# Key stacks sent chunk by chunk, chunk 3 normalized on VectorE, and a new order of the front and of GpSimd's last splits

## The chip, the cores and the metric

One Trainium2 chip, all 8 cores, one launch. Each core computes 256 of the 2048 tokens and gets the whole sequence, rotated so that its own tokens come first. The time is device microseconds of the slowest core; the cores don't talk to each other.

## The reference

A pre-norm transformer layer in float32 on x (1, 2048, 128), with 16 heads of 8 columns:

```
x = x + attn(layernorm(x))          # scores = q k / 8**0.5 + gate_i * sum_k p_k(i,j) * bias_hk
x = x + moe(layernorm(x))           # router with top 2 of 8 experts, gated GELU, F = 512
```

The relation probabilities p_k(i, j) are a softmax over three classes of li[i] + lj[j] + rel_b for every pair of tokens, so a core makes them for 256 x 2048 pairs.

## The kernel before, in words

The kernel is written in engine queues with semaphores by hand; the order in the text of an engine's block is the order of its queue.

**Front.** The sequence has four chunks (c) of 512 tokens. Per chunk VectorE takes statistics, ScalarE and VectorE the root, then the four tiles of 128 tokens are normalized (`normalize`: two on VectorE, L913, two on ScalarE, L671), TensorE transposes them (`tokens`, L1294), ScalarE copies them into xT (L676), TensorE makes keys (`keys`, L1299). A key is kept as the sum of two half precision parts: ScalarE makes the high part kh (L680), VectorE the low part kl (`low_keys`, L921, semaphore kl). The own queries (L1318) get the same (ScalarE qum L687, VectorE qud L963) and GpSimd spreads them into tiles qb (`queries`, L581). SyncE copies the key parts from SBUF to SBUF into kst (`stack_keys`, L372), three row blocks for each of two sides, by halves of the sequence: 12 transfers of 128 KB.

TensorE makes for each chunk three rows of logits (`logits(c, r)`, L1329; r = 0, 1, 2), ScalarE four exponentials from them for each of two token tiles (`relation_exps(c, t)`, L698), VectorE (tile 0) and GpSimd (tile 1) add them up (`sums`, L973 and L975, L557 and L559), and ScalarE makes a probability from each sum by a logarithm and an exponential (L707, L713). The high and low half precision parts of the probabilities (L718, L566) are written to DRAM and read back in stacks (`write_parts` L382, `read_stack` L392 and L397) by SyncE. In between TensorE makes 32 products of queries and keys (`maxima`, L1345, in three banks) and VectorE the maximum of each (L980). VectorE gathers these into a shift (`shift`, L1003), which TensorE transposes (L1379) before the score steps. Before the last maxima and these transposes it runs products without use (`keep_busy`, L1369).

**Score steps.** 64 steps (4 units of 64 queries by 16 key tiles): biases (L1393), products (L1436), exponential (L796), product with the values (L1481). Maxima of the later units run beside them (L993). Steps 8 and 12 wait for the stacks of the second half of the sequence, the second of them for its last quarter.

**Hidden tiles.** 64 tiles n = (token tile t, expert e, ft): `up` (L1550), GELU (L849), gating (L1185), `down` (L1564), sum (L1198). Routing of the second token tile runs beside the first 32: VectorE makes a first guess of a root (L168), GpSimd improves it in 12 small steps (`improve_root_beside`, L187 to L193), first for the layer norm (semaphore rs1; VectorE then normalizes, L1058, at n = 13, and TensorE transposes the tile at n = 15), then for the router's norm (hrs1; VectorE goes on with it at n = 25, L1088). GpSimd also splits the up-weights of each expert into two half precision parts (`split_w1(e)`, L637, L640, L643), from a raw buffer that SyncE loads (`load_w1`, L432) once the split two experts before is done. The first 32 tiles need these parts, expert by expert; `load_w2` (L441) brings the down-weights in four pieces.

Of the kernel before, what the change touches and what calls it, by code (L numbers as in the profile page):

```python
# [18 lines left out]
ALU = mybir.AluOpType  # L19
# [129 lines left out]

ROOT_GUESS = 0x5F3759DF
# [47 lines left out]
def layer(nc, sb, sem, g):  # L200
# [4 lines left out]
    with ExitStack() as ctx:  # L205
# [71 lines left out]
        names = ["first", "later", "bn", "rs", "xn", "xn_act", "tr", "xt", "kc", "kh", "kl", "units", "w_small", "w_q",  # L277
                 "w_nat", "w_rel", "q_ps", "qum", "qud", "qb", "nat_ps", "nat", "turn", "gexp", "w_top", "gate", "gparts", "zero_a", "a_out", "a_in",
                 "v_ps", "v", "v_ones", "b_ps", "ex", "add0", "add1", "add_last", "sum0", "sum1", "sum_last", "ln", "prob", "hi", "lo",
# [8 lines left out]
        for half in range(HALVES):  # L288
            s[f"k_in{half}"] = sem(f"a_k_in{half}", ctx)
            for w in range(P // UQ):  # L290
                for v in range(SIDES):
                    s[f"st_in{half}{w}{v}"] = sem(f"a_st_in{half}{w}{v}", ctx)
                    if half:
                        s[f"st_late{half}{w}{v}"] = sem(f"a_st_late{half}{w}{v}", ctx)
        for w in range(P // UQ):
            s[f"p_out{w}"] = sem(f"a_p_out{w}", ctx)
        for t in range(QT):
            for name in ("ag", "rs", "h", "hrs", "hg", "r", "w"):
                s[f"{name}{t}"] = sem(f"e_{name}{t}", ctx)
        K_INS = 16 * 3 * SIDES  # L300
        UB = UQ // IB // SIDES
# [55 lines left out]
        with nc.Block() as block:  # L357

            @block.sync
            def _(sp):  # L360
# [4 lines left out]

                def stack_keys(half):

                    sp.wait_ge(s["kl"], 2 * (half + 1))
                    here = slice(half * CW, (half + 1) * CW)
                    for first, part in ((0, kh), (LOW_QUERIES, kh), (LOW_KEYS, kl)):  # L370
                        for v in range(SIDES):
                            sp.dma_start(kst[v * SIDE + first:v * SIDE + first + PIECE, :, here],  # L372
                                         part[v * SIDE:(v + 1) * SIDE, here]).then_inc(s[f"k_in{half}"], 16)

# [28 lines left out]

                sp.wait_ge(s["units"], 1)
                stack_keys(0)
                sp.wait_ge(s["gparts"], 2 * QT)
                for z in range(2):
                    sp.dma_start(a_dram[z].rearrange("(t p) a h -> p t (a h)", p=P),
                                 gparts[:, z].rearrange("p t r n h -> p t (r n h)")).then_inc(s["a_out"], 16)
                stack_keys(1)  # L410

# [8 lines left out]
                def load_w1(e):  # L420
                    if e == 0:
                        sp.wait_ge(s["xn"], FC * ON_DVE)
                        sp.wait_ge(s["xn_act"], FC * (CT - ON_DVE))
                    elif e == 1:
                        sp.wait_ge(s["kc"], FC)
                        sp.wait_ge(s["v_ps"], FC)
                        sp.wait_ge(s["b_ps"], 3 * FC)
                    else:
                        sp.wait_ge(s["w_lo"], W1_PIECES * (e - 1))
                    for half in range(2):  # L430
                        here = slice(half * F, (half + 1) * F)
                        sp.dma_start(w1raw[e % 2][:, here], w1[e, :, here]).then_inc(s[f"w1_in{e % 2}{half}"], 16)  # L432
                    sp.wait_ge(s[f"w1_in{e % 2}0"], 16 * (e // 2 + 1))
# [12 lines left out]
                write_parts(0, 0, 1)  # L446
                for half in range(HALVES):
                    sp.wait_ge(s[f"k_in{half}"], K_INS)
                stack_landed(0, 0, 0)
# [40 lines left out]
                load_w2(0)  # L490
                load_w1(6)
                load_w2(1)
                load_w1(7)
                load_w2(2)
# [7 lines left out]
            def _(pool):  # L502
# [149 lines left out]
                pool.wait_ge(s["lo"], place(1, 1) + 2)  # L652
                for e in range(1, E - 1):
                    split_w1(e)
                improve_root_beside(nc, pool, s["rs1"], g, QT - 1)
                split_w1(E - 1)
                improve_root_beside(nc, pool, s["hrs1"], g, QT - 1)

            @block.scalar
            def _(act):  # L660
# [21 lines left out]
                def high_queries():  # L682

                    act.wait_ge(s["w_q"], 4)
                    for gr in range(GROUPS):
                        act.wait_ge(s["q_ps"], gr // 2 * 2 + 2)
                        nc.scalar.activation(qum[:, gr, :], banks[OWN_QUERIES[gr // 2]][:, gr % 2 * OWN:(gr % 2 + 1) * OWN],  # L687
                                             ACT.Identity, bias=bqm[:, gr:gr + 1], scale=C("qmask")).then_inc(s["qum"], 1)
# [58 lines left out]
                tokens(2)  # L747
                normalize(3)
                high_queries()
# [35 lines left out]
                top_columns(0)  # L785
                relation_exps(3, 0)
                for step in (logarithm, probability):
                    for r in range(2):
                        step(0, 1, r, QUARTERS[0])
                relation_exps(3, 1)  # L790

# [101 lines left out]
            def _(dve):  # L893
# [13 lines left out]
                def normalize(c):  # L907
                    tiles = slice(CT * c, CT * (c + 1))
                    dve.wait_ge(s["rs"], ROOT_STEPS * c + 6)
                    nc.vector.scalar_tensor_tensor(offset[:, tiles], mv[:, tiles, 0], -1.0, rstd[:, tiles], ALU.mult,  # L910
                                                   ALU.mult).then_inc(s["rs"], 1)
                    for t in range(CT * c, CT * c + ON_DVE):
                        nc.vector.tensor_scalar(xn[:, t, :], xs[:, t, :], mv[:, t, 0:1], rstd[:, t:t + 1],  # L913
                                                ALU.subtract, ALU.mult).then_inc(s["xn"], 1)
# [44 lines left out]


                for gr in range(GROUPS):
                    dve.wait_ge(s["qum"], gr // 2 * 2 + 2)
                    nc.vector.scalar_tensor_tensor(qud[:, gr, :], banks[OWN_QUERIES[gr // 2]][:, gr % 2 * OWN:(gr % 2 + 1) * OWN],  # L963
                                                   bqs[:, gr:gr + 1], qum[:, gr, :], ALU.add,
                                                   ALU.subtract).then_inc(s["qud"], 1)
# [11 lines left out]
                def maxima(lo, hi):  # L977
                    for m in range(lo, min(hi, MAXS)):
                        dve.wait_ge(s["mxs"], m + 1)
                        nc.vector.reduce_max(mx[:, m:m + 1], max_banks[m % len(max_banks)], AX_X).then_inc(s["mxused"], 1)  # L980
# [208 lines left out]
                def gather(to):  # L1189
# [6 lines left out]
                    else:  # L1196
                        dve.wait_ge(s["acc"], to)
                    nc.vector.scalar_tensor_tensor(xs[:, t, :], banks[SUM_BANK][:, 0:P], down_wts[:, t, e:e + 1], xs[:, t, :],  # L1198
                                                   ALU.mult, ALU.add).then_inc(s["acc"], 1)

                sums(0)
                low_keys(2)
                maxima(0, 2)
                low_keys(3)
                maxima(2, 4)
                sums(1)
# [70 lines left out]
            def _(pe):  # L1277
# [7 lines left out]
                def tokens(c):  # L1285
                    for t in range(CT * c, CT * (c + 1)):
                        i = t - CT * c
                        if i < ON_DVE:
                            pe.wait_ge(s["xn"], ON_DVE * c + i + 1)
                        else:  # L1290
                            pe.wait_ge(s["xn_act"], (CT - ON_DVE) * c + i - ON_DVE + 1)
                        if c >= 2 and t == CT * c:
                            pe.wait_ge(s["xt"], c - 1)
                        ins = nc.tensor.transpose(banks[TRANSPOSED[c % 2]][:, t % CT * P:(t % CT + 1) * P], xn[:, t, :], C("ident"))  # L1294
                    ins.then_inc(s["tr"], 1)
# [52 lines left out]
                def maxima(lo, hi):  # L1348

                    for m in range(lo, hi):  # L1350
                        if m == 0:
                            pe.wait_ge(s["qb"], 1)
                        if m == THIRD:
                            pe.wait_ge(s["kl"], 3)
                        if m >= len(max_banks):
                            pe.wait_ge(s["mxused"], m - len(max_banks) + 1)
                        max_product(0, m, max_banks[m % len(max_banks)])
# [231 lines left out]
                keys(3)  # L1589
                logits(1, 0)  # L1590
                logits(1, 1)
                pe.wait_ge(s["kl"], 2)
                pe.wait_ge(s["k_in0"], K_INS)
                maxima(0, 2)
                logits(1, 2)
                maxima(2, 5)
                logits(2, 0)
# [8 lines left out]
                logits(3, 0)  # L1606
                pe.wait_ge(s["k_in1"], K_INS)
                maxima(13, 17)
# [230 lines left out]
```

## Time and profile before

| | |
|---|---|
| time, median of 2 runs | 207.7 us (206.96 to 208.44) |
| the profiled execution's own time | 205.85 us |
| its span, slowest core (core 2) | 204.1 us |
| spans of the 8 cores | 200.6 to 204.1 us |
| busy: TensorE, VectorE, ScalarE, GpSimd | 91%, 74%, 73%, 55% |

The profile is of one execution. Its span runs from the first to the last instruction of a core. Busy shares are means over the three stages above, which have different limits. In timelines "x2" after a row says that two instructions were merged, and the duration is that of both; the bracket gives the idle time before and what ended it. PE is TensorE, PEld its weight load, DVE VectorE, ACT ScalarE, POOL GpSimd, SP SyncE.

### The profile page before, as it was taken

The numbers are of one execution on the slowest core, as the hardware profiler recorded it, in microseconds if no ns is written. First come the engines' busy times: TensorE is split into PE (matmuls) and PEld (weight loads), VectorE is DVE, ScalarE is ACT, GpSimd is POOL, SyncE is SP. The second block draws the span as 40 slices with busy tenths as digits, with TensorE's granted clock in tenths as the row PEclk, the third lists the DMA queues.
The fourth block names the chain that finished last, engine by engine and source line by source line (L and its number), as shares of the span: only waits on it lengthen the run. The fifth ranks groups of instructions, "written<-read, shape, count | busy, mean of one in ns | idle before, by whom it ended". The sixth has DMA issues, their size and how long they took to land.

```text
span 204.1 us, 8179 instructions; the slowest of 8 cores (200.6 to 204.1 us)
## 1 busy us (share of the span) xinstructions
PE 186.7 (91%) x3437; PEld 133.9 (66%) x3437; DVE 150.8 (74%) x386; ACT 149.9 (73%) x260; POOL 111.5 (55%) x184
## 2 busy tenths in 40 slices
PE   8699787889769999999999999999999999899994
PEld 8676223244337777576676767766666798899994
DVE  0598499998587989888799989736254778677673
ACT  2078999998797799998668776698879555554661
POOL 8943256599998808969000027596799449400000
PEclk9999999999988999999999999999999999999999
DMA  5900929435673266344554752654476440000000
GB/s 121 263 22 14 139 17 135 29 77 130 157 187 99 55 157 205 86 106 128 133 114 128 165 179 61 200 135 123 114 208 175 140 108 3 3 0 16 2 3 13
DMA packets 17429, 21.18 MB, mean 104 GB/s; under 512 B 3504, under 2 KB 11184, under 8 KB 16944
## 3 DMA queue, kind: packets, MB, share of 16 engines
q1 hardware_dynamic: 17248, 20.19, 40.4%
q10 hardware_dynamic: 144, 0.47, 1.1%
q8 instruction: 27, 0.44, 0.9%
q14 instruction: 10, 0.08, 0.1%
HBM read 14.69 MB, written 4.39 MB: 93 GB/s over the span
## 4 chain that ended last, share of the span: by engine, by line
PE 55%; DVE 14%; ACT 7%; issue 6%; DMA 5%; POOL 5%; SPq 3%; POOLq 0%; DVEq 0%; ACTq 0%
PE psO L1481 13%; PE psS L1393 8%; DVE mx L993 8%; PE psS L1436 7%; PE psM L1564 5%; DMA kst<-pst 5%; PE psS L1550 4%; PE psM L1345 4%; SPq L372 3%; PE psS L1329 2%; ACT xn L796 2%; DVE mx L980 2%; POOL prob L643 1%; PE psM L1550 1%; ACT ex L698 1%
## 5 line engine op out<-in xcount | busy, mean ns | idle before, releaser
L796 ACT ACTIVATE xn<-psS 128x1024 f32<-128x1024 f32 x64 | 65.2, 1023 | 17.3 <-PE psS L1393 16.5
L993 DVE TENSOR_REDUCE mx<-psM 128x1 f32<-128x512 f32 x92 | 58.7, 683 | 8.3 <-PE psM L1345 7.4
L1345 PE MATMUL psM<-kst,qb 64*128 64x512 f16 x114 | 42.2, 387 | 4.8 <-DVE mx L980 2.1
L1481 PE MATMUL psO<-xn,V 128*17 128x128 f32 x1024 | 41.7, 278 | 0.6 <-issue 0.6
L1436 PE MATMUL psS<-qb,kst 64*128 64x128 f16 x512 | 36.2, 218 | 0.2 <-ACT qb L780 0.2
L1393 PE MATMUL psS<-acur,pst 48*128 48x64 f16 x768 | 30.6, 192 | 0.6 <-ACT xn L796 0.5
L1481 PEld LDWEIGHTS psO<-xn,V 128*17 128x17 f32 x1024 | 22.9, 97 | 9.1 <-issue 3.5
L1393 PEld LDWEIGHTS psS<-acur,pst 48*128 48x128 f16 x768 | 21.1, 95 | 11.2 <-issue 8.8
L1436 PEld LDWEIGHTS psS<-qb,kst 64*128 64x128 f16 x512 | 24.5, 95 | 0.5 <-ACT qb L780 0.3
L849 ACT ACTIVATE G<-psS,b1s 128x128 f32<-128x128 f32 x43 | 15.5, 367 | 11.1 <-PE psS L1550 6.3
L1564 PE MATMUL psM<-pst,hid 128*128 128x128 f32 x128 | 21.1, 289 | 0.8 <-DVE xs L1198 0.5
L1550 PE MATMUL psS<-xp,prob 128*128 128x128 f16 x258 | 20.2, 219 | 0.1
L1345 PEld LDWEIGHTS psM<-kst,qb 64*128 64x128 f16 x114 | 10.5, 94 | 14.2 <-DVE mx L980 6.4
L1185 DVE SCALAR_TENSOR_TENSOR hid<-psS,b1s,G 128x128 f32<-128x128 f32 x43 | 14.6, 348 | 6.3 <-ACT G L849 5.3
L637 POOL TENSOR_SCALAR xT<-xT 128x256 f32<-128x256 f32 x16 | 6.1, 403 | 24.0 <-DMA xT<-w 24.0
L566 POOL TENSOR_TENSOR pp<-prob,pp 128x512 f16<-128x512 f32 (+1 forms) x7 | 16.8, 2413 | 3.7 <-ACT pp L718 3.3
L1564 PEld LDWEIGHTS psM<-pst,hid 128*128 128x128 f32 x128 | 16.7, 191 | 1.6 <-issue 1.1
L1550 PEld LDWEIGHTS psS<-xp,prob 128*128 128x128 f16 x258 | 16.7, 98 | 1.1 <-issue 0.6
L557 POOL TENSOR_TENSOR prob<-prob,ex 128x1024 f32<-128x1024 f32 x6 | 14.1, 2351 | 5.6 <-ACT ex L698 5.5
L980 DVE TENSOR_REDUCE mx<-psM 128x1 f32<-128x512 f32 x22 | 14.6, 684 | 1.3 <-PE psM L1345 0.6
L1329 PE MATMUL psS<-xT,dJb 128*128 128x512 f32 x24 | 13.1, 627 | 1.5 <-DMA kst<-pst 1.5
L849 ACT ACTIVATE G<-psO,b1s 128x128 f32<-128x128 f32 x21 | 7.7, 366 | 6.1 <-DVE hid L1185 4.2
(210 smaller groups left out, 333.6 us busy)
## 6 DMA issues: line engine op xcount, KB each, us to landing
p_parts<-pp SPq DMA_DIRECT2D x7, 512.0 KB, 4.5
pst<-p_parts SPq DMA_DIRECT2D x10, 256.0 KB, 3.5
xs<-w SPq DMA_DIRECT2D x8, 256.0 KB, 3.5
xT<-w SPq DMA_DIRECT2D x8, 256.0 KB, 3.9
pst<-w SPq DMA_DIRECT2D x4, 512.0 KB, 4.5
pst<-p_parts SPq DMA_DIRECT2D x14, 128.0 KB, 3.0
kst<-pst SPq DMA_DIRECT2D x12, 128.0 KB, 4.5
xs<-x SPq DMA_DIRECT2D x4, 256.0 KB, 7.5
```

The source lines that it names most:

```text
L566: nc.gpsimd.tensor_tensor(a[:, first:end, 1, cols], prob[:, t, c, first:end, cols], a[:, first:end, 0, cols], ALU.subtract).then_inc(s["lo ...
L796: nc.scalar.activation(ET[:, k % 2, :], psS[:, k % 2, :], ACT.Exp).then_inc(s["exps"], 1)
L849: nc.scalar.activation(G[:, n % PACE, :], banks[X2_BANKS[n % PACE]][:, 0:P], ACT.Gelu_apprx_tanh, bias=b1s[:, e, FT + ft:FT + ft + 1], sca ...
L980: nc.vector.reduce_max(mx[:, m:m + 1], max_banks[m % len(max_banks)], AX_X).then_inc(s["mxused"], 1)
L993: nc.vector.reduce_max(mx[:, job.m:job.m + 1], max_banks[job.bank], AX_X).then_inc(s["mxused"], 1)
L1329: nc.tensor.matmul(banks[row % 4], dJb[:, r, :], xT[:, cols(c)], start=True, stop=True).then_inc(s["b_ps"], 1)
L1345: nc.tensor.matmul(out, qb[side, n, gr].rearrange("p z i -> p (z i)"), kst[side, gr, cols(c)], start=True, stop=True).then_inc(s["mxs"], 1)
L1393: return nc.tensor.matmul(score_bank(k, v).rearrange("p (h i) -> p h i", h=HPS)[:, :, at:at + IB], stacks[t, c][side, b, jj * P:(jj + 1) * P],
L1436: ins = nc.tensor.matmul(score_bank(k, v)[:, gr * P:(gr + 1) * P], kst[side, gr, j * P:(j + 1) * P], qb[side, n, gr].rearrange("p z i -> p ...
L1481: ins = nc.tensor.matmul(psO[32 * r:32 * r + VW, a * P:(a + 1) * P], V[:, j, at, :], ET[:, k % 2, at * P:(at + 1) * P], start=j == 0 and a ...
L1550: ins = nc.tensor.matmul(banks[bank][:, 0:P], w1p[:, e, wpart, here], xp[:, xpart, t, :], start=k == 0, stop=k == 2)
L1564: ins = nc.tensor.matmul(banks[SUM_BANK][:, 0:P], hid[:, to % 2, ft, :], w2s[:, e, ft, :], start=ft == 0, stop=ft == FT - 1)
```

## The change

- SyncE stacks the keys by chunk: 24 transfers of 64 KB, each group of six after its own low part (kl at least c + 1), two groups before and two after the write of the gate parts. TensorE waits for a chunk's keys at that chunk's first maximum (every eighth), no longer at maxima 0 and 13.
- Chunk 3 is normalized by VectorE alone (four tiles). VectorE also makes qum for the last two of four query groups, after all query products; ScalarE makes the first two.
- TensorE: maxima 0 and 1 go ahead of logits (1, 1), maximum 2 ahead of logits (1, 2). VectorE: maxima 0 and 1 go ahead of its first sums, and low keys 3 comes behind maximum 2.
- ScalarE: the exponentials of chunk 3, tile 1 go ahead of the first quarter's logarithms and probabilities.
- SyncE loads up-weights 7 ahead of the second piece of the down-weights. GpSimd splits all experts first and then improves both roots.

```diff
+def on_dve(c):
+    return CT if c == FC - 1 else ON_DVE
...
-                def stack_keys(half):
-                    sp.wait_ge(s["kl"], 2 * (half + 1))
-                    here = slice(half * CW, (half + 1) * CW)
+                def stack_keys(c):
+                    sp.wait_ge(s["kl"], c + 1)
+                    here = cols(c)
                     for first, part in ((0, kh), (LOW_QUERIES, kh), (LOW_KEYS, kl)):
...
                 stack_keys(0)
+                stack_keys(1)
                 sp.wait_ge(s["gparts"], 2 * QT)
...
-                stack_keys(1)
+                stack_keys(2)
+                stack_keys(3)
...
                 load_w1(6)
+                load_w1(7)
                 load_w2(1)
-                load_w1(7)
...
                 pool.wait_ge(s["lo"], place(1, 1) + 2)
-                for e in range(1, E - 1):
+                for e in range(1, E):
                     split_w1(e)
-                improve_root_beside(nc, pool, s["rs1"], g, QT - 1)
-                split_w1(E - 1)
-                improve_root_beside(nc, pool, s["hrs1"], g, QT - 1)
+                for roots in ("rs1", "hrs1"):
+                    improve_root_beside(nc, pool, s[roots], g, QT - 1)
...
-                    for gr in range(GROUPS):
+                    for gr in range(GROUPS // 2):
                         act.wait_ge(s["q_ps"], gr // 2 * 2 + 2)
...
                 tokens(2)
-                normalize(3)
                 high_queries()
...
                 relation_exps(3, 0)
+                relation_exps(3, 1)
                 for step in (logarithm, probability):
                     for r in range(2):
                         step(0, 1, r, QUARTERS[0])
-                relation_exps(3, 1)
...
-                    for t in range(CT * c, CT * c + ON_DVE):
+                    for t in range(CT * c, CT * c + on_dve(c)):
...
+                dve.wait_ge(s["w_q"], 4)
+                dve.wait_ge(s["q_ps"], GROUPS)
+                for gr in range(GROUPS // 2, GROUPS):
+                    nc.vector.tensor_scalar(qum[:, gr, :], banks[OWN_QUERIES[gr // 2]][:, gr % 2 * OWN:(gr % 2 + 1) * OWN],
+                                            C("qmask"), bqm[:, gr:gr + 1], ALU.mult, ALU.add).then_inc(s["qum_dve"], 1)
...
+                maxima(0, 2)
                 sums(0)
                 low_keys(2)
-                maxima(0, 2)
+                maxima(2, 3)
                 low_keys(3)
-                maxima(2, 4)
+                maxima(3, 4)
                 sums(1)
...
+                        if m % (SIDES * GROUPS) == 0:
+                            pe.wait_ge(s[f"k_in{m // (SIDES * GROUPS)}"], K_INS)
...
                 logits(1, 0)
+                maxima(0, 2)
                 logits(1, 1)
-                pe.wait_ge(s["kl"], 2)
-                pe.wait_ge(s["k_in0"], K_INS)
-                maxima(0, 2)
+                maxima(2, 3)
                 logits(1, 2)
-                maxima(2, 5)
+                maxima(3, 5)
...
                 logits(3, 0)
-                pe.wait_ge(s["k_in1"], K_INS)
                 maxima(13, 17)
```

## Rows read from the trace of the kernel before

**Rows 1.** Table of cores: span in us, mean granted TensorE clock
```profile
core 1: 203.6 us, clock 0.983
core 2: 204.1 us, clock 0.992
...
core 6: 203.9 us, clock 0.991
```

**Rows 2.** Chain that ended last; a stretch (busy PE PEld DVE ACT POOL, clock, DMA, GB/s)
```profile
54.05 0.44 PE psX L1379 x4
...
58.00:60.00 2.00, 1.30 (x27) 1.00 (x27) 1.99 (x4) 2.00 (x4) 2.00 (x2) 0.88 0.90 200
```

**Rows 3.** Core 2, timeline 8 to 26 us: start, us, engine, line, operation, idle before
```profile
19.36 0.59 DVE L913 TENSOR_SCALAR xn<-xs,mv,rstd 128x128 f32<-128x128 f32 x2
...
20.26 1.91 ACT L687 ACTIVATE qum<-psM,bqm,cst 128x256 f16<-128x256 f32 x4
...
21.29 1.78 DVE L963 SCALAR_TENSOR_TENSOR qud<-psM,bqs,qum 128x256 f16<-128x256 f32 x4 [1.33 <-ACT qum L687]
...
22.05 0.58 ACT L676 COPY xT<-psO 128x512 f32<-128x512 f32 x1
...
22.69 1.12 PE L1299 MATMUL psO<-xT,cst 128*128 128x512 f32 x2 [0.24 <-ACT xT L676]
...
24.99 1.23 DVE L973 TENSOR_TENSOR prob<-prob,ex 128x1024 f32<-128x1024 f32 x1 [1.92 <-ACT ex L698]
```

**Rows 4.** Core 2, timeline 24 to 54 us
```profile
26.86 0.74 DVE L921 SCALAR_TENSOR_TENSOR pst<-psX,cst,pst 128x512 f16<-128x512 f32 x1
...
27.85 1.29 DVE L980 TENSOR_REDUCE mx<-psM 128x1 f32<-128x512 f32 x2 [0.25 <-PE psM L1345]
...
28.22 1.36 ACT L698 ACTIVATE prob<-psS,turn 128x512 f32<-128x512 f32 x2
...
33.23 2.00 ACT L707 ACTIVATE prob<-prob 128x1024 f32<-128x1024 f32 x2 [0.19 <-DVE prob L975]
...
39.26 0.69 DVE L980 TENSOR_REDUCE mx<-psM 128x1 f32<-128x512 f32 x1 [0.30 <-PE psX L1345]
...
52.47 0.44 DVE L1003 TENSOR_REDUCE shpad<-mx 64x8 f32<-64x32 f32 x2
```

**Rows 5.** Key stacks on core 2: SyncE's issues, time to landing, one stretch
```profile
18.82 3.88 SPq L372 DMA_DIRECT2D kst<-pst  x6
...
DMA to landing us min/median/max: 3.4/4.5/5.8
...
22.00:23.00 1.00, 0.76 (x3) 0.30 (x2) 0.97 (x3) 1.00 (x3) 0.00 (x0) 1.00 1.05 121
```

**Rows 6.** Core 2, timeline of SyncE and TensorE, 75 and 76 us
```profile
75.46 1.23 SPq L432 DMA_DIRECT2D xs<-w  x2
...
75.94 0.28 PE L1393 MATMUL psS<-acur,pst 48*128 48x64 f16 x4
```

**Rows 7.** Timeline of GpSimd: core 6, then core 2, then core 1
```profile
164.81 0.19 POOL L187 TENSOR_TENSOR newton<-rstd 128x1 f32<-128x1 f32 x1 [0.99 <-DVE rstd L168]
...
167.96 1.51 POOL L637 TENSOR_SCALAR xT<-xT 128x256 f32<-128x256 f32 x4
...
170.87 2.55 POOL L643 TENSOR_TENSOR prob<-xT,prob 128x256 f16<-128x256 f32 x4
...
164.95 0.19 POOL L187 TENSOR_TENSOR newton<-rstd 128x1 f32<-128x1 f32 x1 [4.47 <-DVE rstd L168]
...
164.42 0.19 POOL L187 TENSOR_TENSOR newton<-rstd 128x1 f32<-128x1 f32 x1 [3.29 <-DVE rstd L168]
```

**Rows 8.** The stops: VectorE on core 6, VectorE and TensorE on core 2
```profile
168.04 0.41 DVE L1058 TENSOR_SCALAR xn<-xs,mv,rstd 128x128 f32<-128x128 f32 x1 [0.27 <-POOL rstd L193]
...
176.74 0.32 DVE L1088 TENSOR_SCALAR hr<-hr,mv,rstd 128x64 f32<-128x64 f32 x1 [0.96 <-POOL rstd L193]
...
177.90 0.34 PE L1550 MATMUL psM<-xp,prob 128*128 128x128 f16 x3 [0.64 <-DVE hid L1185]
```

More of the change, by code:

```diff
@@ L277, in layer @@
         names = ["first", "later", "bn", "rs", "xn", "xn_act", "tr", "xt", "kc", "kh", "kl", "units", "w_small", "w_q",
-                 "w_nat", "w_rel", "q_ps", "qum", "qud", "qb", "nat_ps", "nat", "turn", "gexp", "w_top", "gate", "gparts", "zero_a", "a_out", "a_in",
+                 "w_nat", "w_rel", "q_ps", "qum", "qum_dve", "qud", "qb", "nat_ps", "nat", "turn", "gexp", "w_top", "gate", "gparts", "zero_a", "a_out", "a_in",
                  "v_ps", "v", "v_ones", "b_ps", "ex", "add0", "add1", "add_last", "sum0", "sum1", "sum_last", "ln", "prob", "hi", "lo",
@@ L288, in layer @@
         for half in range(HALVES):
-            s[f"k_in{half}"] = sem(f"a_k_in{half}", ctx)
             for w in range(P // UQ):
@@ L299, in layer @@
                 s[f"{name}{t}"] = sem(f"e_{name}{t}", ctx)
+        for c in range(FC):
+            s[f"k_in{c}"] = sem(f"a_k_in{c}", ctx)
         K_INS = 16 * 3 * SIDES
@@ L372, in stack_keys @@
                             sp.dma_start(kst[v * SIDE + first:v * SIDE + first + PIECE, :, here],
-                                         part[v * SIDE:(v + 1) * SIDE, here]).then_inc(s[f"k_in{half}"], 16)
+                                         part[v * SIDE:(v + 1) * SIDE, here]).then_inc(s[f"k_in{c}"], 16)
                 def parts_made(t, c, cols=WHOLE):
@@ L421, in load_w1 @@
                     if e == 0:
-                        sp.wait_ge(s["xn"], FC * ON_DVE)
-                        sp.wait_ge(s["xn_act"], FC * (CT - ON_DVE))
+                        sp.wait_ge(s["xn"], FC * ON_DVE + CT - ON_DVE)
+                        sp.wait_ge(s["xn_act"], (FC - 1) * (CT - ON_DVE))
                     elif e == 1:
@@ L446, in _ @@
                 write_parts(0, 0, 1)
-                for half in range(HALVES):
-                    sp.wait_ge(s[f"k_in{half}"], K_INS)
+                for c in range(FC):
+                    sp.wait_ge(s[f"k_in{c}"], K_INS)
                 stack_landed(0, 0, 0)
@@ L958, in _ @@
                         variance_with_eps(nc, s["rs"], LN_EPS, g, tiles)
+                dve.wait_ge(s["w_q"], 4)
[3 more added lines that the diff above has]
+                                            C("qmask"), bqm[:, gr:gr + 1], ALU.mult, ALU.add).then_inc(s["qum_dve"], 1)
                 for gr in range(GROUPS):
-                    dve.wait_ge(s["qum"], gr // 2 * 2 + 2)
+                    if gr < GROUPS // 2:
+                        dve.wait_ge(s["qum"], GROUPS // 2)
+                    else:
+                        dve.wait_ge(s["qum_dve"], gr - GROUPS // 2 + 1)
                     nc.vector.scalar_tensor_tensor(qud[:, gr, :], banks[OWN_QUERIES[gr // 2]][:, gr % 2 * OWN:(gr % 2 + 1) * OWN],
@@ L1287, in tokens @@
                         i = t - CT * c
-                        if i < ON_DVE:
+                        if i < on_dve(c):
                             pe.wait_ge(s["xn"], ON_DVE * c + i + 1)
```

## The prediction

> **What bounds the kernel now.** I read the table of cores first: the slowest sets the time. It is core 2, and core 6 is 0.2 us below it [rows 1]. Core 2's span is 204.1 us and its execution took 205.85 us, so 1.75 us lie outside the span; that execution is 1.85 us below the 207.7 us median of the runs shown. So I work out a difference on the profiled execution and put it on 207.7.
>
> Then I read the chain of waits. Its front part (0 to 55 us) ends with ScalarE's last relation exponential, three keep-busy products and the shift transposes behind them at 54.05 [rows 2]. VectorE had the shift ready at 52.91 (52.47 + 0.44) [rows 4], so ScalarE ends last, and VectorE's 32 maxima are a step behind it. From 55 to 156 us TensorE runs the 64 score steps nearly without a gap. From 156 us come 64 hidden tiles; there the view of waits shows two stops behind GpSimd, which improves the roots of the second token tile between its weight splits [rows 7, 8]. The change touches the front and this last part, so I take the two apart, and between them the SyncE queue, which carries one long chain of writes and reads of the probability parts.
>
> **ScalarE's relief.** ScalarE loses two normalizations, which it does before it starts the queries at 20.26, and two of four query activations (about 0.9 of 1.91 us) [rows 3]. VectorE gains two normalizations, 0.29 us apart (0.59 for two): it has chunk 3 normalized at 19.36 + 1.18 = 20.54, just after ScalarE was done with it before. All four query products were there when it began at 20.26; the first two are there about 1 us sooner. So it does its two query parts from 19.3 on and copies the transposed chunk at about 20.95 rather than 22.05: a gain of 1.1 us there. VectorE's two new query operations are not in the trace in this form. Lower bound: the 128x128 normalization's 0.29 us pitch; upper bound: the 128x256 subtraction from the same banks, 0.445 us pitch (1.78 us for four) [rows 3]. I take the upper, as size and source are the same: VectorE ends the queries at 20.54 + 0.9 + 1.78 = 23.2, where it was at 23.07, and GpSimd's first query tile follows 1 us behind, at about 24.3 instead of 24.2. Nothing is gained or lost there.
>
> **Key stacks by chunk.** SyncE issues six transfers in 3.88 us, 0.64 us each [rows 5]. Now the first chunk waits for one low part only (0.7 us, and a wait of 0.2 before the second), so it starts at 17.8 rather than 18.82, and its last transfer is issued at 21.05. The shortest time to landing is 3.4 us [rows 5]; with half the bytes I take 3.2, so chunk 0 stands at about 24.25. The twelve added issues cost 12 x 0.64 = 7.7 us of SyncE time. Behind the stacks stand the reads of the gate parts (through at about 38.7) and then the first write of probability parts. That waits for ScalarE's six operations of 1 us from 33.2 on and GpSimd's low parts behind them [rows 4], so not before 40: nothing, and up to 1 us if issues take a quarter longer.
> How the DMA engines take 1 KB pieces the trace of before doesn't show. While the first stacks were under way the engines were full (share 1.05) at 121 GB/s [rows 5]: 128 KB in 1.06 us. If that limit is in bytes, 64 KB take 0.53 us, less than an issue, and the 24.25 holds. If it is in pieces, 64 KB take 1.06 us too and chunk 0 stands at about 26.4. I take the first, and keep the second for the range.
> The Trainium skill speaks against smaller transfers ("DMA: Bandwidth & Descriptors", Bandwidth: "Transfers under 64 KB are descriptor-dominated", with 0.95 us for 64 KB), and for them in the same section, since it puts the penalty on HBM only. By its 0.95 us chunk 0 would stand at about 25.9, by its other sentence at 24.25.
>
> **The new order of the front.** TensorE's last key product began at 22.69 after a wait of 0.24 us for ScalarE's copy [rows 3]; that wait is gone and the transposes are 0.2 us later, so it begins at 22.5. The logits (1, 0) behind it take as long as it, 0.9 each. So TensorE reaches the first two maxima at about 24.35, with query tile and keys there at the same moment; VectorE took them at 27.85 before [rows 4]. But VectorE now takes them ahead of its sums. It starts them at 24.8, where before it started the sums at 24.99 [rows 3]. Maxima 0 and 1 cost 1.25 us, the sums 1.9 (24.99 to 26.86), the low part 0.7 [rows 3, 4]: low part 2 is done at about 28.7. TensorE's third maximum waits for just this low part, and behind it now stand the logits (1, 2), which before went out ahead of it. So they come at 29.1 to 30.1, while ScalarE wants them at 20.95 + 0.57 for the copy + 2 x 0.6 for high keys + 10 exponentials at 0.57 (28.22 to 29.36 for two) [rows 4] = 28.4: it waits 1.7 us, and its gain is gone. Its chunk-1 exponentials end near 33.6, VectorE's second sums too (33.55), and the probabilities of the first half begin at 33.65 rather than 33.23 [rows 4]: **0.4 us later**.
> Then the last four exponentials go ahead of the quarter's four logarithms and probabilities (2 us: each is half of an operation of 1 us [rows 4]). ScalarE is out of the way by about 51.5, and VectorE ends last: with the stop ahead of maximum 13 gone (0.3 us) [rows 4] its shift comes at 52.91 + 0.43 - 0.3 = 53.05. The shift transposes stand at 53.3 rather than 54.05, so TensorE's loop starts **0.75 us earlier**.
> That can't be kept. The parts are written 0.4 us later and pass through SyncE; I take half of it, 0.2, as left, since one of the writes on the way waits for GpSimd and not for the queue (bounds 0 and 0.4). The last quarter of unit 0 lands when SyncE moves on, at 75.46 before, while TensorE wants it at 75.94 [rows 6]. Slack 0.5 us: with +0.2 on the one side the loop can be no more than 0.3 us early from there. Front, net: -0.3 us on TensorE (bounds -0.75 to +1.8), +0.2 us on the SyncE chain that feeds the weight loads (bounds 0 to +2.3).
>
> **The last part.** Before: GpSimd ends split 6, waits for the root's guess, improves it in 12 steps (on core 6 164.81 to 167.96, 3.2 us), and only then splits the last weights (167.96 to 170.87 + 2.55, 5.4 us) [rows 7]. That made the second root late: VectorE stood 0.96 us for it, TensorE 0.64 us behind that [rows 8]. Now split 7 goes first. It is used from tile 28 on, the root from tile 13 on, and now the root waits for it. How late the root gets is 5.4 us less what GpSimd stood idle before it: 4.47 on core 2 and 3.29 on core 1, but 0.99 on core 6 [rows 7]. So it is 0.95, 2.1 and 4.4 us late. VectorE had no slack there, it already waited 0.27 us for this root [rows 8], and TensorE's transpose two tiles on stands in its queue ahead of all further tiles; I allow 0.15 us of slack. The stop at the second root goes, as it then starts at its guess: -0.64. Net: core 2 +0.2, core 1 +1.3, **core 6 4.4 - 0.15 - 0.64 = +3.6 us**.
> Weight transfer 7 goes ahead of the second down-weight transfer on SyncE. The latter is issued some 6 us later, and each one behind it follows; by the order of use each has still 3 us. Nothing, unless a landing takes over 7 us.
>
> **The sum.** Core 6 goes from 203.9 to 203.9 + 3.6 + 0.2 = 207.7, core 1 (203.6) to about 205.1, core 2 to 204.5. The slowest core goes from 204.1 to 207.7, +3.6 us: the profiled execution would take 209.4. How late GpSimd is depends on transfers, core by core, so another execution has another worst core; without a core like 6 it is +1.0. I take +2.6, between the two: 207.7 + 2.6 = **210.3 us**.
>
> **Rivals.** (1) *The splits are early enough.* If in most executions every core's GpSimd stands 5 us or more before the root, as core 2 nearly does, the root isn't late, the 0.64 us is won and the front gives -0.3 to -0.75: 206.3 to 206.8. Decides from an idle time of 5.4 us on the slowest cores. For it: core 2, the slowest, is near; against it: core 6 and core 1. Chance 0.27.
> (2) *The stacks are bound by pieces.* Chunk 0 at 26.4 puts VectorE's whole front 2.1 us back; sums, parts and the SyncE chain with it, and with this chain the splits: 210.3 + 2.1 = 212.4. For it: full engines at 121 GB/s have some cost, and nothing shows it to go by bytes. Against it: nothing shows it to go by pieces. Chance 0.13.
> (3) *The clock.* Core 2's mean is 0.992 [rows 1]: 0.008 x 204 = 1.7 us lost at the lower of two levels, in a stretch that begins before 60 us (0.88 granted over 58 to 60), where TensorE was busy for only 1.3 of 2 us [rows 2]. The new order makes a second sparse stretch near 27 us. A second fall would add about 1.7 us (212.0), none at all would take 1.7 off (208.6). Chance 0.08.
> (4) The relief of ScalarE arrives whole (the chunk-1 logits are not held up): front -1.1, the last part as forecast: 208.9; it lies in the forecast's own range and takes 0.1 of its chance.
>
> **How the numbers follow.** Forecast (208.2 to 212) 0.52. The range takes in (1) and most of (2): 206.2 to 212.5. A difference under about 2%, 4.2 us, is what a measurement of this kernel can't tell from none. Faster by over 2% (under 203.5) needs the clock and (1) together: 0.04. Slower (over 211.9): (2), a second fall, and the upper end of the forecast: 0.2. Within: 0.76.
>
> **What would show it.** Right: key transfers of 64 KB landing about 3.2 us after issue; first maximum near 24.8; ScalarE standing 1 to 2 us for the logits in chunk 1; ScalarE's last relation exponential 1 to 2 us ahead of VectorE's shift; VectorE standing 1 us and more for the first root on most cores, over 3 us on one, and none or little for the second; TensorE idle at its token transpose. Wrong: no wait for the first root on any core; or key transfers 1 us apart in landing; or a loop that starts over 0.5 us later.

## The result, and where the time went

The changed kernel takes 211.8 us (median of 11 runs, 209.2 to 218.7), the kernel before 208.8 beside it (10 runs): ratio 1.0152, 95% interval [1.0081, 1.0223]. I had said 210.3 against 207.7. So the size is near, and it lies in the range, but the parts it was made of are not: the front, which was to be 0.3 us cheaper, costs about 2.6 (experiment 1), and the last part, which was to cost most of the 2.6 us that I added, costs 0.5 to 2.0 in the medians. Ratios here compare the fast runs of both kernels, which leaves out many of a kernel's own long runs, while medians take all runs, so I give both. A third figure is the middle core: the median of the eight spans of a run, then the median of these over all runs. One late core doesn't move it. It is 205.8 us for the changed kernel and 203.8 to 204.0 for the kernel before, beside the experiments.

The table of cores after, to be read beside [rows 1]: the span in us and the mean granted clock. The profile is of an execution of 214.1 us. All eight cores lost clock, and core 7, the slowest, is a case of its own.

```profile
core 2: 206.7 us, clock 0.975
core 3: 205.9 us, clock 0.983
...
core 6: 205.6 us, clock 0.975
core 7: 212.3 us, clock 0.959
```

The timeline of core 2 after (start, us, engine, line, operation, in brackets the idle time and what ended it). It answers to [rows 3] and [rows 4].

```profile
19.58 1.10 DVE L921 TENSOR_SCALAR xn<-xs,mv,rstd 128x128 f32<-128x128 f32 x4
20.61 0.98 DVE L972 TENSOR_SCALAR qum<-psM,cst,bqm 128x256 f16<-128x256 f32 x2
21.11 0.59 ACT L685 COPY xT<-psO 128x512 f32<-128x512 f32 x1 [0.38 <-PE psO L1311]
21.52 1.64 DVE L979 SCALAR_TENSOR_TENSOR qud<-psM,bqs,qum 128x256 f16<-128x256 f32 x4
24.75 0.39 PE L1362 MATMUL psM<-kst,qb 64*128 64x512 f16 x2 [0.25 <-DMA kst<-pst]
25.16 1.29 DVE L996 TENSOR_REDUCE mx<-psM 128x1 f32<-128x512 f32 x2 [2.01 <-PE psM L1362]
26.37 1.22 DVE L989 TENSOR_TENSOR prob<-prob,ex 128x1024 f32<-128x1024 f32 x1
26.99 2.80 POOL L567 TENSOR_TENSOR prob<-prob,ex 128x1024 f32<-128x1024 f32 x1 [2.71 <-ACT ex L707]
27.62 2.72 DVE L991 TENSOR_SCALAR prob<-prob 128x1024 f32<-128x1024 f32 x1
30.26 0.74 DVE L929 SCALAR_TENSOR_TENSOR pst<-psX,cst,pst 128x512 f16<-128x512 f32 x1
31.05 0.60 PE L1362 MATMUL psX<-kst,qb 64*128 64x512 f16 x1 [4.70 <-DVE pst L929]
31.59 2.07 PE L1346 MATMUL psS<-xT,dJb 128*128 128x512 f32 x2
33.70 1.27 ACT L707 ACTIVATE ex<-psS,turn 128x512 f32<-128x512 f32 x2 [5.05 <-PE psS L1346]
37.13 2.04 ACT L716 ACTIVATE prob<-prob 128x1024 f32<-128x1024 f32 x2
55.90 0.44 DVE L1019 TENSOR_REDUCE shpad<-mx 64x8 f32<-64x32 f32 x2
```

Read it from the longest idle time back. ScalarE stands 5.05 us for logits (L707 behind L1346). These stand in TensorE's queue behind one maximum product, which waits 4.70 us for low keys 2 (L929). And low keys 2 wait for L991, the cap of VectorE's first sums, a 128x1024 operation that takes 2.72 us. The same operation on the second sums takes 0.69 us, and it was 0.69 us on all cores in the kernel before. What runs beside it is GpSimd's L567. On all eight cores L991 took 2.71 or 2.72 us, and ScalarE stood 4.64 to 5.05 us.

The trace of the kernel before held a warning that I overlooked. On core 2 VectorE's second add took 1.56 us rather than the 1.23 of its first [rows 3], beside GpSimd's cap:

```profile
30.36 1.04 POOL L559 TENSOR_SCALAR prob<-prob 128x1024 f32<-128x1024 f32 x1
30.91 1.56 DVE L973 TENSOR_TENSOR prob<-prob,ex 128x1024 f32<-128x1024 f32 x1
```

On all eight cores it was 1.56 to 1.72 us. In the changed kernel GpSimd has nothing to do at that moment, and the same add takes 1.22.

Windows of core 2 after: length, busy us of PE, PEld, DVE, ACT and POOL, granted clock, DMA share, GB/s.

```profile
22.00:23.00 1.00, 1.00 (x3) 0.38 (x2) 1.00 (x3) 1.00 (x3) 0.00 (x0) 1.00 0.38 130
...
28.00:32.00 4.00, 0.95 (x2) 0.52 (x3) 3.30 (x3) 0.64 (x2) 3.15 (x2) 0.63 0.05 8
32.00:36.00 4.00, 4.00 (x6) 0.69 (x5) 2.74 (x4) 2.30 (x5) 0.00 (x0) 0.51 0.30 100
```

While it all stands, TensorE is busy for 0.95 of the 4 us from 28 to 32, with a mean granted clock of 0.63. From about 29.5 to 36 us the clock is at the lower of its levels (0.5, 1.2 GHz). The logits pair takes 2.07 us there, and 1.13 at full clock. Before, core 2 had 1.00 in both windows; only core 1 had a fall before 40 us. After, it is all eight, seven of them for some 7 us. A second fall, near 60 to 66 us, was there on six cores before [rows 2] and is there on seven now.

In the last part, VectorE's wait for the first root by core (0 to 7) is 1.10, 0.27, 0.29, 2.32, 0.28, 0.50, 0.66 and 5.27 us; before it was 0.26 to 0.28 on all. The rows of core 7 and of core 2, beside [rows 7] and [rows 8]:

```profile
169.66 2.55 POOL L653 TENSOR_TENSOR prob<-xT,prob 128x256 f16<-128x256 f32 x4
172.18 0.19 POOL L194 TENSOR_TENSOR newton<-rstd 128x1 f32<-128x1 f32 x1
...
175.40 0.35 DVE L1074 TENSOR_SCALAR xn<-xs,mv,rstd 128x128 f32<-128x128 f32 x1 [5.27 <-POOL rstd L200]
175.81 0.47 PE L1529 MATMUL psX<-cst,xn 128*128 128x128 f32 x1 [4.69 <-DVE xn L1074]
```
```profile
168.46 0.20 POOL L194 TENSOR_TENSOR newton<-rstd 128x1 f32<-128x1 f32 x1 [0.22 <-DVE rstd L175]
```

On core 7 GpSimd comes from the last split straight to the root, 3.2 us of steps, and TensorE stands 4.69 us. On core 2 GpSimd was ready 0.22 us before the root's guess.

### The profile page after: what moved, and what is told of

It is laid out like the page before. It is cut to its first block, busy times and chain, and to the rows that moved or that the text cites. A ratio compares the mean times of both kernels' runs of the same rounds, so it can differ in the third digit from the quotient of the medians.

```text
span 212.3 us, 8195 instructions; the slowest of 8 cores (203.8 to 212.3 us)
## 1 busy us (share of the span) xinstructions
PE 190.1 (90%) x3437; PEld 136.5 (64%) x3437; DVE 153.0 (72%) x390; ACT 148.6 (70%) x256; POOL 112.0 (53%) x184
## 4 chain that ended last, share of the span: by engine, by line
DMA 43%; PE 23%; POOL 17%; DVE 4%; ACT 4%; SPq 4%; issue 3%; POOLq 0%; DVEq 0%
DMA pst<-p_parts 12%; DMA p_parts<-pp 12%; DMA ex<-p_parts 8%; PE psM L1583 6%; POOL prob L653 6%; DMA xs<-w 6%; PE psS L1569 5%; POOL prob L650 4%; DMA xs<-x 3%; PE psS L1346 3%; SPq L400 2%; POOL xs L647 2%; POOL xT L647 2%; DMA xT<-w 2%; POOL pp L576 2%
## 5 line engine op out<-in xcount | busy, mean ns | idle before, releaser
L1500 PE MATMUL psO<-xn,V 128*17 128x128 f32 x1024 | 41.2, 278 | 0.1
L1583 PE MATMUL psM<-pst,hid 128*128 128x128 f32 x128 | 22.1, 298 | 0.5 <-DVE xs L1214 0.3
L1569 PE MATMUL psS<-xp,prob 128*128 128x128 f16 x258 | 21.2, 226 | 0.0
L567 POOL TENSOR_TENSOR prob<-prob,ex 128x1024 f32<-128x1024 f32 x6 | 14.3, 2377 | 8.8 <-ACT ex L707 8.8
L1569 PEld LDWEIGHTS psS<-xp,prob 128*128 128x128 f16 x258 | 17.6, 102 | 1.0 <-issue 0.4
L1583 PEld LDWEIGHTS psM<-pst,hid 128*128 128x128 f32 x128 | 17.6, 200 | 1.0 <-issue 0.5
L1346 PE MATMUL psS<-xT,dJb 128*128 128x512 f32 x24 | 14.5, 686 | 0.4 <-ACT prob L707 0.4
L707 ACT ACTIVATE ex<-psS,turn 128x512 f32<-128x512 f32 x16 | 10.4, 720 | 5.0 <-PE psS L1346 5.0
```

The lines of the kernel that those rows point to most:

```text
L1346: nc.tensor.matmul(banks[row % 4], dJb[:, r, :], xT[:, cols(c)], start=True, stop=True).then_inc(s["b_ps"], 1)
L1500: ins = nc.tensor.matmul(psO[32 * r:32 * r + VW, a * P:(a + 1) * P], V[:, j, at, :], ET[:, k % 2, at * P:(at + 1) * P], start=j == 0 and a ...
L1569: ins = nc.tensor.matmul(banks[bank][:, 0:P], w1p[:, e, wpart, here], xp[:, xpart, t, :], start=k == 0, stop=k == 2)
L1583: ins = nc.tensor.matmul(banks[SUM_BANK][:, 0:P], hid[:, to % 2, ft, :], w2s[:, e, ft, :], start=ft == 0, stop=ft == FT - 1)
```

## The experiments

Two theories at first. **Late root**, my forecast's: the front is neutral and the root costs. **Late logits**: ScalarE's 5 us wait costs, and the cure is to let the logits go ahead. All kernels were timed in five rounds beside the kernel before.

**1. The root first again**, in the changed kernel (GpSimd).

```diff
-                for e in range(1, E):
+                for e in range(1, E - 1):
                     split_w1(e)
-                for roots in ("rs1", "hrs1"):
-                    improve_root_beside(nc, pool, s[roots], g, QT - 1)
+                improve_root_beside(nc, pool, s["rs1"], g, QT - 1)
+                split_w1(E - 1)
+                improve_root_beside(nc, pool, s["hrs1"], g, QT - 1)
```

> The changed kernel with GpSimd's old order alone: the layer norm's root before split 7. If the late root costs what the profile of the changed kernel shows (VectorE stands 0.3 to 5.3 us for it by core, 0.3 on most), VectorE waits 0.3 us for the root on every core, 1 us for the router's root, and the slow executions of the changed kernel (212 to 218 us) are rarer: median 2 us under the changed kernel, about 1 us over the kernel before. If the front makes all of the loss, nothing moves: 3 us over before.

Measured: 210.5 us (208.9 to 211.3), ratio 1.0123 [1.0062, 1.0184]. The wait for the first root is 0.26 to 0.28 us on all cores, that for the second 0.96 to 0.98 again. None of its 6 runs is over 211.3 us, but most of the loss is there: the middle core has 206.4 us against 203.8 in the kernel before. It isn't in the root.

**2. The logits first** (TensorE), and **3. both**.

```diff
                 logits(1, 1)
-                maxima(2, 3)
                 logits(1, 2)
-                maxima(3, 5)
+                maxima(2, 5)
```

> The changed kernel with TensorE's logits (1, 2) ahead of maximum 2. Theory: ScalarE's stand of 4.7 to 5.0 us in chunk 1 goes, the first probabilities begin about 2 us sooner, and TensorE has 1 us more work in its empty stretch of 26 to 30 us: 1.5 to 2.5 us under the changed kernel, more if the second fall of the clock goes too (3.4 us at half speed less per window). Rival, by which the late root makes the loss: under 0.5 us.

> Both edits. If the front and the late root add up: 3 to 4 us under the changed kernel, level with the kernel before or up to 1 us under it.

Measured: 214.1 us, ratio 1.0289 [1.0221, 1.0357], and 214.0 us, 1.0209 [1.0107, 1.031]. The cure makes it worse, and late logits fall. In the trace of 2, core 1, ScalarE no longer waits for logits, but one step on for VectorE's second sums:

```profile
36.27 2.00 ACT L716 ACTIVATE prob<-prob 128x1024 f32<-128x1024 f32 x2 [4.99 <-DVE prob L991]
...
32.00:36.00 4.00, 4.00 (x6) 0.62 (x5) 3.96 (x4) 0.00 (x0) 3.60 (x2) 0.50 0.35 101
36.00:40.00 4.00, 3.24 (x13) 2.01 (x12) 2.63 (x5) 3.73 (x4) 0.00 (x0) 0.50 0.39 88
```

L991 still takes 2.72 us there on all cores. The wait at L707 was only where VectorE's delay came out; and the low clock lasts longer (11.1 us a core up to 52 us, 6.4 in the changed kernel). The middle core has 207.9 us.

**4. The last part alone**, on the kernel before: load_w1(7) ahead of load_w2(1) on SyncE and all splits ahead of both roots on GpSimd, as in the change.

> The kernel before with the last part of the change alone: weight transfer 7 ahead of the down-weights' second piece, split 7 ahead of the first root. By the forecast +1 to +3.5 us over the kernel before, VectorE standing for the first root by 5.4 us less GpSimd's idle time on each core, and none to 0.3 us for the second. By its rival (the splits are early enough) 0.6 us under the kernel before.

Measured: 209.8 us (207.0 to 218.4), ratio 0.9987 [0.9927, 1.0046]; 5 of 12 runs are over 210.5 us, of the kernel before 2 of 17. The middle core has 204.1 us. The first root is late on one core of eight in its trace (a wait of 1.98 us on core 6), and that core is the slowest, by 1.8 us. So most cores lose nothing to the last part. But the time is the slowest core's, and by the medians of all runs it costs 0.5 us here (209.8 against 209.2), which is within the noise.

The new theory, **block**: VectorE's cap and GpSimd's sums, both over 128x1024 of 32 bits in SBUF (the core's on-chip memory), don't run side by side. Its rival, **holes**: TensorE's early maxima leave it idle, the clock falls, and L991 is a symptom.

**5. The first sums ahead of the early maxima** (VectorE alone; TensorE's order stays), and **6. the same with the root first**, the edit of 1.

```diff
-                maxima(0, 2)
                 sums(0)
                 low_keys(2)
+                maxima(0, 2)
                 maxima(2, 3)
```

> The changed kernel with VectorE's order in front of the shared part turned: the first chunk's sums and cap and low keys 2 stand ahead of the maxima 0 and 1, as in the kernel before; TensorE's order and all else are the changed kernel's. Block theory: in the changed kernel the cap of the first sums (0.69 us before) falls beside GpSimd's first sums and takes 2.71 us on all 8 cores, and low keys 2, maximum 2, logits (1,2) and ScalarE's first exponentials of that tile stand behind it. Here the cap runs ahead of GpSimd's sums: 0.6 to 0.8 us again, low keys 2 made near 27 us instead of 29.1, ScalarE's wait for logits under 3 us instead of 4.97, and 1.5 to 2.5 us less than the changed kernel, near the kernel before (ratio 0.995 to 1.01). Clock theory: TensorE's low clock from 28 us comes from the holes between the early maxima and not from VectorE's block: the granted clock of 28 to 36 us stays 0.5 to 0.9 and the time within 0.5 us of the changed kernel's (ratio 1.012 to 1.018). Rival, the late roots: nothing changes at all, ratio 1.015.

> The run above, and GpSimd makes the first root of the last parts ahead of its last weight split, as in the kernel before. Block theory: its gain and that of the root order (1.0152 to 1.0123 when done alone in the changed kernel) add up: 0.3 to 0.6 us below the run above, ratio 0.99 to 1.005, and no run above 212 us. If the root wait is hidden in most runs anyway, the median is the same as that of the run above and only the long runs go.

Measured: 208.6 us, ratio 0.9947 [0.9893, 1.0], and **206.6 us, ratio 0.9897 [0.9857, 0.9937]**, the best kernel of all by both, though one of its 12 runs took 229.0 us. The middle core has 201.9 and 202.0 us. Core 3 of 5:

```profile
24.35 0.70 DVE L991 TENSOR_SCALAR prob<-prob 128x1024 f32<-128x1024 f32 x1
...
25.93 2.35 POOL L567 TENSOR_TENSOR prob<-prob,ex 128x1024 f32<-128x1024 f32 x1 [2.70 <-ACT ex L707]
...
28.00:32.00 4.00, 2.45 (x7) 0.57 (x5) 3.94 (x6) 3.81 (x7) 2.18 (x3) 1.00 0.38 109
```

The cap is 0.69 or 0.70 us on all cores, ScalarE has no wait for logits left, and six of eight cores keep the full clock up to 40 us. The time at which VectorE starts its last reduction for the shift (L1019, the median of the cores) goes from 55.2 us to 51.3 (52.1 before).

**7. The chunked stacks alone**, on the kernel before, and **8. ScalarE's relief alone**: the diff's parts for the key stacks and their waits, and its parts for chunk 3 and the masked queries.

> The kernel before with the key stacks sent chunk by chunk (24 transfers of 64 KB, four semaphores, TensorE and SyncE waiting per chunk) and nothing else of the change. Neutral theory: transfers are not on the path when the maxima stand where they stood; ratio 0.998 to 1.004. Rival, SyncE's queue: 12 more issues stand ahead of the gate parts and of the first stacks of relations, chunk 3's landing is later, and the shared part begins up to 0.7 us later: ratio 1.002 to 1.006.

> The kernel before with VectorE doing chunk 3's normalised tiles and half of the queries' masked parts for ScalarE, and nothing else of the change. Relief theory: ScalarE comes to the first exponentials 1 us earlier, the shared part begins 0.5 to 1 us earlier, ratio 0.995 to 0.998. Block theory: VectorE's first cap is 0.9 to 1.2 us later than the 26.25 us of before and so meets GpSimd's first sums (27.9 us before); it takes 2 to 2.7 us instead of 0.69, low keys 2 come 2 to 3 us later and so logits (1,2): ratio 1.000 to 1.012, with the long cap visible in its profile.

Measured: 209.0 us, ratio 1.0028 [0.9985, 1.0072], neutral; and 207.3 us, ratio 0.9956 [0.9926, 0.9986], a small gain. Block had expected the long cap in 8 too, and missed: it is 0.69 us on all cores. On four of them it begins at 24.34 or 24.35 us, where GpSimd's sums begin at 25.9. So the relief brings GpSimd's sums forward by 1.15 us (27.09 to 25.93 on core 3), and VectorE's with them. Only with two maxima ahead do they meet: on core 3 the cap begins at 26.27. The relief alone is harmless, and by 5 so are TensorE's early maxima; together with the maxima ahead of VectorE's sums they make the loss. The maxima ahead of the sums without the relief were not run.

**9. One wait**, in the changed kernel, nothing moved: GpSimd's first sums wait for VectorE's first cap.

```diff
                     pool.wait_ge(s["ex"], EXPS * c + 4 * (t + 1))
+                    if t == 1 and c == 0:
+                        pool.wait_ge(s["sum0"], 1)
```

> The changed kernel with one wait added and nothing moved: GpSimd's first sums (second tile, chunk 0) wait until VectorE's cap of the first sums is done, so that the two cannot run side by side. Block theory: the cap takes 0.69 us instead of 2.71, low keys 2 come about 2 us earlier (26.9 to 27.3 us), ScalarE's wait for logits shrinks from 4.75 to under 3.3 us, GpSimd's sums start 0.7 to 1 us later without anyone waiting for them; ratio 0.997 to 1.008, 1.5 to 3 us under the changed kernel. Order theory (the place of VectorE's first sums behind two maxima costs, not the block): the cap is short but the times stay at 1.012 to 1.018. Rival: GpSimd's sums, later by 1 us, delay its splits and all that follows, ratio above 1.015.

Measured: ratio 0.9962 [0.9909, 1.0015]. Its median of all runs is 211.2 us, as 7 of its 12 runs are over 210.5: it still has the late root (5.07 us on core 6 of its trace, its slowest core by 3.7 us). The middle core, which a late root on one core doesn't move, has 203.8 us: 2.0 less than the changed kernel, and level with the kernel before. Core 3 of the changed kernel, then of 9:

```profile
25.93 2.50 POOL L567 TENSOR_TENSOR prob<-prob,ex 128x1024 f32<-128x1024 f32 x1 [2.70 <-ACT ex L707]
...
26.27 2.71 DVE L991 TENSOR_SCALAR prob<-prob 128x1024 f32<-128x1024 f32 x1
...
32.22 1.27 ACT L707 ACTIVATE ex<-psS,turn 128x512 f32<-128x512 f32 x2 [4.64 <-PE psS L1346]
```
```profile
26.27 0.69 DVE L993 TENSOR_SCALAR prob<-prob 128x1024 f32<-128x1024 f32 x1
26.88 0.74 DVE L931 SCALAR_TENSOR_TENSOR pst<-psX,cst,pst 128x512 f16<-128x512 f32 x1
27.10 2.34 POOL L569 TENSOR_TENSOR prob<-prob,ex 128x1024 f32<-128x1024 f32 x1 [3.88 <-ACT prob L709]
```

The cap begins at the same 26.27 us in both, and takes 2.71 us beside GpSimd's operation and 0.69 without it. That is the block shown by itself: holes alone would have kept it long. ScalarE's wait for the logits is 1.62 to 1.93 us on three cores, 2.5 to 2.7 on four and 3.55 on one, and the low clock in the front lasts about 3 us on six cores, 7 on two; in the changed kernel it was 7 on seven and 3 on one. TensorE still stands 2.4 to 2.8 us for low keys 2.

So taking away the block, with the longer fall of the clock that goes with it, takes away the whole loss against the kernel before. It isn't all that 5 wins: its middle core is another 1.9 us below that of 9. In 5 the sums are ahead of the maxima, low keys 2 come sooner, ScalarE doesn't wait and six cores keep the full clock. That part is the price of the order and of the clock that goes with it, and these runs don't part the two.

**10. The last exponentials back** behind the first quarter, in kernel 6.

> The kernel with the first sums ahead of the early maxima and the first root ahead of the last weight split (ratio 0.9897), but ScalarE's last exponentials of the relations stand behind the first quarter's logarithms and probabilities again, as in the kernel before. If moving them ahead was worth nothing: 0.988 to 0.992. If it was part of the gain (the first parts or VectorE's sums came sooner): 0.992 to 0.996. If it cost (the first quarter's probabilities later by one pair of exponentials, 0.4 us and more): 0.985 to 0.988.

Measured: 207.0 us, ratio 0.9935 [0.9898, 0.9971]. The interval overlaps that of 6 and the medians differ by 0.4 us: what this move is worth stays open, between nothing and 0.8 us.

## The prediction, step by step

**ScalarE's relief**: right up to chunk 0. I had 1.1 us; its second exponentials of chunk 0 (L707) begin at 21.69 instead of 22.83 us on the cores that start first, and VectorE's two query operations have the pitch that I took (0.98 us for two). **Key stacks**: mis-sized but harmless. I had 3.2 us to landing and bytes as the limit; it is 2.5 us by the page of the profile (group of DMA issues: how many, KB each, us to landing), and rival 2, which had chunk 0 at 26.4, is out. TensorE had keys and queries at 24.75 on core 2; I had 24.35.

```profile
kst<-pst SPq DMA_DIRECT2D x24, 64.0 KB, 2.5
```

**The new order of the front** is the step that failed, and it is the sum of VectorE's work on the way to low keys 2. I took "the sums 1.9" from [rows 3] and [rows 4], as durations of VectorE alone, and moved them to a place where another engine uses the same memory. They take 3.9 (26.37 to 30.26), and low keys 2 are done at 31.0 rather than 28.7. ScalarE waits 5.05 us rather than 1.7, and the probabilities begin at 37.13 rather than 33.65: 2.0 of these 3.5 us are the block and 0.4 the later start; the other 1.1 arise on TensorE between low keys 2 and the logits, where at the lower clock the maximum product takes 0.60 us instead of 0.39 and the logits pair 2.07 instead of 1.13. With the block gone (9), the wait is 1.6 to 2.7 us on seven cores, near the 1.7 that I had worked out. The shift is ready at 56.34 (55.90 + 0.44) rather than 53.05, and its transposes begin at 56.40 rather than 53.3; they began at 54.03 before. A loop that starts over 0.5 us later was one of my signs of being wrong, and it came in: over the eight cores the median start of the transposes is 2.2 us later. That ScalarE is done ahead of VectorE's shift was right: its last exponential ends at 54.45 (53.17 + 1.28), 1.9 us ahead.

**The clock**: rival 3, to which I gave 0.08, came in, on every core and not only on one. I had named the sparse stretch near 27 us as its source, and put a low chance on it. 9 shows the fall without the block: it is still on all eight cores, for about 3 us on six of them, and that kernel is level with the one before (0.9962). So the stop that the new order makes on TensorE is enough for a fall, and the block makes most falls about twice as long. In 5 the stop for low keys 2 is gone and six cores have no fall. What the clock alone costs stays open: no pair of kernels differs in it alone.

**The last part**: the mechanism is there (core 7, 5.27 us), and the relief at the second root too (0.96 to 0.27 us). The size was too large. I had waits of over 1 us on most cores, from GpSimd's idle time of one execution, and three of eight cores have them. Rival 1 (0.27), no late root on any core, holds on most cores and not for the time: in each of the five traces with the root last (the changed kernel, 2, 4, 5, 9) some core waits 1.98 us or more, and the core with the longest wait is the slowest of the eight. The difference of the all-run medians is 0.5 us in 4, 1.3 for the changed kernel against 1, and 2.0 for 5 against 6. Only the last is, just, clear of the noise, and there the ratios differ by 0.5%, with intervals that overlap. The spread shows more: with the root last, the kernels 4, 5 and 9 have 15 of 36 runs over 210.5 us; with the root first, 6, 7, 8, 10 and the kernel before beside the experiments have 14 of 124. Few of these long runs have a trace, so that each of them comes from a late root is likely and not shown.

So that the time was near was luck: a loss of about 2.6 us in the front, where I had forecast a gain of 0.3, made up for a last part that I had too dear.

## What to carry to other kernels

When an edit moves a VectorE operation over 32-bit data in SBUF, look at what GpSimd does at its new time, and cost it as if the two ran one after the other (no run here tried other types). Check this for edits that move GpSimd's work forward as well, since here GpSimd's sums came 1.15 us forward and met a cap that had gone back. Look in the trace of before for the same operation at two durations. When a wait has grown, follow it back to an operation whose duration has changed before reordering what stands at the wait: the reorder at the symptom cost another 1.4%. A wait that one core in eight has still sets the time, since the slowest core does: ask how often some core has it and not how many cores do.

## What the runs showed of the hardware

**The block** goes both ways. GpSimd's sums take 2.35 us alone. On core 2 of the changed kernel they begin at 26.99, while VectorE's add (L989, 26.37 to 27.59) runs, and take 2.80; they end at 29.79, 2.17 us after the cap began. In 1 on core 1 they began 1.17 us ahead of the cap, took 3.34, and again ended 2.17 us after its start. The cap is 2.71 to 2.72 us in all 32 cases (eight cores of the changed kernel and of 1, 2 and 3), however long GpSimd had been at it. That fits GpSimd standing until VectorE's add is through, and the cap then standing until GpSimd is through. The Trainium skill ("SBUF — State Buffer", SBUF: two separate sides) says that VectorE and GpSimd share one pair of ports to SBUF under an exclusive lock: a VectorE operation with two inputs in SBUF, or in a mode that uses two ports, and a GpSimd operation that reads SBUF exclude each other for a whole instruction. These traces agree, with 2.0 us of blocking of the cap on every core. VectorE's maxima, which read PSUM (the memory of TensorE's results), took 0.68 us beside the same GpSimd operation (core 2 before, 29.71 us).

**A small operation that stood for long.** In the trace of 10, two cores have spans of 211.0 and 210.2 us, the others 201.5 to 205.2. On core 3 an operation of 128x8 elements of the router (L1176) took 7.74 us while GpSimd ran its weight splits without a gap, and on core 6 the same took 8.02. On both it ended within 0.1 us of the last of these splits (159.43 + 2.54 = 161.97 on core 3), after at least 12 more GpSimd operations:

```profile
154.26 7.74 DVE L1176 TENSOR_SCALAR apart<-apart 128x8 f32<-128x8 f32 x1 [2.99 <-ACT apart L849]
...
159.43 2.54 POOL L653 TENSOR_TENSOR prob<-xs,prob 128x256 f16<-128x256 f32 x4
...
162.49 0.37 PE L1547 MATMUL psM<-cst,wts 128*8 128x128 f32 x1 [4.56 <-DVE wts L1182]
```

Elsewhere it or its neighbours lost at most about 1.3 us, in the kernel before too. So a VectorE operation seems to be able to lose to many GpSimd operations in a row; no run was made to test it. That this is the cause of single very long runs (225.2, 223.6 and 229.0 us in 7, 8 and 6) was not tried.

**The smaller key transfers.** Over 22 to 23 us of core 2 the DMA engines moved 130 GB/s at a busy share of 0.38; before, it was 121 GB/s at 1.05 [rows 5].
